# One attention stage of an eight-stage block: two half passes of 64 units become one pass of 128, with two heads in each transposing DMA and four unread matmuls behind each unit

## The chip, the cores and the metric

The kernel runs on one core of a Trainium2 chip. The metric is the time of the whole program on the device, in microseconds (us); all engines and the DMA queues of the core belong to it.

## The reference, cut to what matters

The program is a chain of four attention stages and four feed-forward stages, each behind a layer norm and with a residual add. The change is in the second attention, which has 16 heads of 16 channels, 1024 query rows (`x`) and 1024 context rows:

```python
q = (x @ Wq + bq) * 1/sqrt(16)
q, k = fq_sym(q, per row and head), fq_sym(k, per row and head)
v = fq_sym(v, per channel)
attn = softmax(q @ k.T)                 # per head, 1024 x 1024
attn = fq_unsigned(attn, per row)       # s = max/255; clip(round(attn/s), 0, 255) * s
x = x + (attn @ v) @ Wp + bp
```

The largest probability of a row becomes 255, so the quantised probability is the whole number round(255 * exp(score - top)), which fits in one byte; the divisor is the row's sum of exponentials. Keys, values and their scales are made in a prologue.

## The kernel before, in words

A tile is 128 query rows; there are 8 (NT), in two halves of 4 (HT). The stage `attention1` is called once for each half, and the norm, the projections and all buffers belong to the half. A unit is one head of one tile: 64 units to a half, 128 in all, head by head within a tile.

Each unit passes through this chain, with a ring of 3 places (NS) of two PSUM banks for its 128x1024 scores:

- PE, `scores` (L884): two 512-column matmuls over 48 rows. It waits until the exponential of three units before has read the place.
- DVE, `top_of` (L1016): maximum over the 1024 scores.
- POOL (L869): one number per row, bias = -scale * top + ln 255.
- ACT (L974): exp(scale * score + bias) as int16, and the row's sum (`den`).
- DVE, `to_bf16` (L1022): int16 to bf16, two units later (BACK).
- SP (L859): one DMA transpose of the 128x1024 bf16 tile, one for each unit.
- PE, `values` (L894): eight matmuls of 16 columns with the transposed probabilities as weights, six units later (LAG). The 16 heads of a tile fill columns 0 to 255 of bank 6.

Beside the units run four pieces of side work per tile, put at fixed heads h by the numbers SCALE_OUT, NEXT_Q, TURN_OUT, PROJECT, ADD, TURN_Q: the quantising of the next tile's queries (DVE, L1001 to L1009), their transposes (PE, L905) and copy (ACT, L956), and of the last tile the scaling by 1/den (DVE, L1026 and L1029), two transposes (PE, L914), two scaled copies (ACT, L962), the output projection (PE, L921) and the add to x (DVE, L1035). All four query projections of a half (PE, L929) are made ahead of its first unit, and so are its norm (L98 to L111, L120) and the bias adds (L994, L1042).

Each engine works through its own list in order; semaphores hold an instruction and all behind it on its engine. A half ends with a barrier, and the second half's norm starts behind it. `ffn1` follows, once for each half; its first instruction on DVE is the `bn_stats` at L98.

What a unit does on DVE, which is the engine of most waits, is these lines:

```python
dve.wait_ge(s_s, u + 1)
nc.vector.tensor_reduce(top[:, u % NA:u % NA + 1], m.two_banks[scores_at(u)][:, :], X, ALU.max).then_inc(s_top, 1)
...
dve.wait_ge(s_exp, u + 1)
nc.vector.tensor_copy(a[:, u % NA, :], a_int[:, u % NA, :]).then_inc(s_a, 1)
```

Of the kernel before, what the change touches and what calls it, by code (L numbers as in the profile page):

```python
# [77 lines left out]
class Norm:  # L78
# [17 lines left out]
    def vector(self, nc, dve, x):  # L96
        for j in range(HT):
            nc.vector.bn_stats(self.stats[:, j, :], x[:, j, :]).then_inc(self.s_stats, 1)  # L98
        dve.wait_ge(self.s_stats, HT)
        for j in range(HT):  # L100
            nc.vector.bn_aggr(self.moments[:, j, :], self.stats[:, j, :]).then_inc(self.s_moments, 1)  # L101
        dve.wait_ge(self.s_std, 1)
        nc.vector.reciprocal(self.rstd[:, :], self.std[:, :]).then_inc(self.s_rstd, 1)
        dve.wait_ge(self.s_rstd, 1)
        for j in range(HT):
            nc.vector.tensor_scalar(self.xn[:, j, :], x[:, j, :], self.moments[:, j, 0:1],  # L106
                                    self.rstd[:, j:j + 1], ALU.subtract, ALU.mult).then_inc(self.s_xn, 1)
# [679 lines left out]
def attention1(nc, sems, m, bank, half):  # L787

# [3 lines left out]
    NA = 6  # L795
    BACK = 2
    with ExitStack() as ctx:
        def sb(name, shape, dt=F32):
            return ctx.enter_context(nc.sbuf_tensor(f"{name}_{half}", shape, dt))

        norm = Norm(nc, ctx, sems, f"a1_{half}")
        xT = sb("a1_xT", [P, KD, HTOK])
        qf = sb("a1_qf", [P, HT, D])
        q_max = sb("a1_qmax", [P, HT, H1])
        q_scale = sb("a1_qscale", [P, HT, H1])
        q_neg = sb("a1_qneg", [P, HT, H1])
        q_inv = sb("a1_qinv", [P, HT, H1])
        q_int = sb("a1_qint", [P, HT, H1, QROWS], BF16)
        qT = sb("a1_qT", [P, H1 // 2, HTOK], BF16)
        top = sb("a1_top", [P, NA])  # L810
        bias = sb("a1_bias", [P, NA])
        a_int = sb("a1_probs_int", [P, NA, T], I16)
        den = sb("a1_den", [P, HT, H1])
        inv = sb("a1_inv", [P, HT, H1])
        a = sb("a1_probs", [P, NA, T], BF16)
        aT = sb("a1_probsT", [P, NA, NT, P], BF16)
        o = qf
        oT = xT

        s_xT = sems("a1_xT_psum")  # L820
        s_xT_sb = sems("a1_xT_sbuf")
        s_q = sems("a1_q_psum")
        s_qb = sems("a1_q_biased")
        s_chain = sems("a1_chain")
        s_zero = sems("a1_q_zeroed")
        s_qi = sems("a1_q_int")
# [6 lines left out]
        s_a = sems("a1_probs")  # L833
        s_aT = [sems(f"a1_probsT{i}") for i in range(NA)]
# [7 lines left out]
        units = [(h, j) for j in range(HT) for h in range(H1)]  # L842
        NU = len(units)

        SCALE_OUT, NEXT_Q, TURN_OUT, PROJECT, ADD, TURN_Q = 5, 8, 7, 9, 11, 12

        def scores_at(u):

            return (u + 1) % NS

        with nc.Block() as block:
            @block.sync
            def _(sp):

                for u in range(NU):
                    sp.wait_ge(s_a, u + 1)
                    if u >= NA:
                        sp.wait_ge(s_o, u - NA + 1)
                    sp.dma_start_transpose(aT[:, u % NA, :, :], a[:, u % NA, :]).then_inc(s_aT[u % NA], 16)  # L859

            @block.gpsimd
            def _(pool):
                nc.gpsimd.memset(q_int[:, :, :, 3 * N1:QROWS], 0.0).then_inc(s_zero, 1)

                for u, (h, j) in enumerate(units):
                    pool.wait_ge(s_top, u + 1)
                    if u >= NA:
                        pool.wait_ge(s_exp, u - NA + 1)
                    nc.gpsimd.tensor_scalar(bias[:, u % NA:u % NA + 1], top[:, u % NA:u % NA + 1], q_neg[:, j, h:h + 1], LN255,  # L869
# [1322 lines left out]
```

## Time and profile before

| What | us |
|---|---|
| median of 3 runs (lowest, highest) | 1180.21 (1177.17, 1185.05) |
| the profiled execution: its own time | 1182.29 |
| the profiled execution: its span | 1180.5 |
| of it, the stage: from its first DVE work to the first of `ffn1` | 212.42 to 485.09 |

The span is from the first instruction to the last; 1.8 us of the execution lie around it. A time in a row is counted from the span's start. Of one engine's instructions that follow one another without a wait, the next starts shortly before the recorded end of the last, so the distance between two starts is what one costs. TensorE's granted clock is given as a share: 1.00 is 2.4 GHz and 0.50 is 1.2 GHz.

### The profile page before, as it was taken

The numbers are of one execution on the slowest core, as the hardware profiler recorded it, in microseconds if no ns is written. First come the engines' busy times: TensorE is split into PE (matmuls) and PEld (weight loads), VectorE is DVE, ScalarE is ACT, GpSimd is POOL, SyncE is SP. The second block draws the span as 40 slices with busy tenths as digits, with TensorE's granted clock in tenths as the row PEclk, the third lists the DMA queues.
The fourth block names the chain that finished last, engine by engine and source line by source line (L and its number), as shares of the span: only waits on it lengthen the run. The fifth ranks groups of instructions, "written<-read, shape, count | busy, mean of one in ns | idle before, by whom it ended". The sixth has DMA issues, their size and how long they took to land. (4 is left out here: it accounts for less than half of the span.)

```text
span 1180.5 us, 16616 instructions
## 1 busy us (share of the span) xinstructions
PE 845.9 (72%) x6231; PEld 563.9 (48%) x6231; DVE 791.3 (67%) x1380; ACT 514.1 (44%) x748; POOL 67.3 (6%) x214
## 2 busy tenths in 40 slices
PE   6347876588857998374644799991247777899997
PEld 4337643323323332152533688881013333788886
DVE  5896556699958998376765544447526674478786
ACT  1755333477845787242421333433024445233332
POOL 1000000122211222000000000001000000000000
PEclk9567658755556555585865799996569999599999
DMA  9540000188854888200000000008740000211101
GB/s 336 119 114 1 1 1 0 21 151 154 155 93 78 154 153 148 41 1 1 1 1 0 1 1 1 1 1 95 176 54 2 3 3 3 67 41 44 52 28 36
DMA packets 174335, 68.77 MB, mean 58 GB/s; under 512 B 143152, under 2 KB 169904, under 8 KB 174256
## 3 DMA queue, kind: packets, MB, share of 16 engines
q1 hardware_dynamic: 173840, 67.58, 27.9%
q8 instruction: 50, 0.82, 0.3%
q14 instruction: 29, 0.24, 0.1%
q10 hardware_dynamic: 416, 0.13, 0.1%
HBM read 26.67 MB, written 7.41 MB: 29 GB/s over the span
## 5 line engine op out<-in xcount | busy, mean ns | idle before, releaser
L974 ACT ACTIVATE a_probs_int<-banks,a_bias,a_qscale 128x1024 int16<-128x1024 f32 x128 | 154.1, 1205 | 48.0 <-POOL a_bias L869 48.0
L1016 DVE TENSOR_REDUCE a_top<-banks 128x1 f32<-128x1024 f32 x128 | 155.4, 1216 | 12.8 <-PE banks L884 12.8
L884 PE MATMUL banks<-kT,a_qT 48*128 48x512 bf16 x256 | 127.9, 606 | 29.9 <-ACT a_probs_int L974 16.6
L1809 DVE TENSOR_REDUCE a_negtop<-banks 128x4 bf16<-128x1024 f32 x64 | 75.5, 1218 | 66.5 <-PE banks L1693 66.4
L1758 ACT ACTIVATE a_e<-banks 128x1024 f32<-128x1024 f32 x64 | 64.7, 1023 | 103.8 <-PE banks L1705 103.8
L894 PEld LDWEIGHTS banks<-v,a_probsT 128*128 128x128 bf16 x1024 | 37.5, 106 | 113.6 <-DMA a_probsT<-a_probs 65.1
L1693 PE MATMUL banks<-a_kop,a_qop 48*128 48x256 bf16 x256 | 28.8, 312 | 49.3 <-DMA a_qop<-q_parts_dram 33.9
L894 PE MATMUL banks<-v,a_probsT 128*128 128x16 bf16 x1024 | 49.1, 177 | 15.0 <-DMA a_probsT<-a_probs 14.9
L1547 DVE TENSOR_TENSOR f_hidden<-f_gelu,banks 128x512 f32<-128x512 f32 x32 | 22.0, 688 | 55.4 <-ACT f_gelu L1517 55.4
L869 POOL TENSOR_SCALAR a_bias<-a_top,a_qneg 128x1 f32<-128x1 f32 x128 | 47.2, 369 | 199.9 <-DVE a_top L1016 189.4
L2035 DVE SCALAR_TENSOR_TENSOR x<-banks,f_comb,x 128x256 f32<-128x256 f32 x128 | 55.5, 476 | 0.2 <-PE banks L1929 0.2
L1022 DVE CAST a_probs<-a_probs_int 128x1024 bf16<-128x1024 int16 x128 | 53.2, 415 | 2.1 <-ACT a_probs_int L974 2.1
L1904 PE MATMUL banks<-f_xT_high,f_w_high 128*128 128x512 f32 x136 | 54.3, 399 | 0.4 <-ACT f_score L1951 0.4
L1904 PE MATMUL banks<-f_xT_low,f_w_high 128*128 128x512 f32 x136 | 54.0, 397 | 0.0
L1904 PE MATMUL banks<-f_xT_high,f_w_low 128*128 128x512 f32 x136 | 53.6, 394 | 0.0
L1471 PE MATMUL banks<-f_xT_high,f_w_high 128*128 128x512 f32 x128 | 51.4, 401 | 1.2 <-DVE f_xT_low L1540 1.2
L1705 PE MATMUL banks<-a_qop,a_kop 49*128 49x256 bf16 x256 | 25.2, 284 | 37.3 <-DMA a_qop<-neg_top_dram 22.3
L1471 PE MATMUL banks<-f_xT_low,f_w_high 128*128 128x512 f32 x128 | 51.1, 399 | 0.0
L1471 PE MATMUL banks<-f_xT_high,f_w_low 128*128 128x512 f32 x128 | 50.8, 397 | 0.0
L1957 ACT ACTIVATE f_silu<-banks 128x512 f32<-128x512 f32 x34 | 20.4, 599 | 63.6 <-PE banks L1904 63.6
L1517 ACT ACTIVATE f_gelu<-banks 128x512 f32<-128x512 f32 x32 | 19.2, 599 | 59.1 <-PE banks L1471 59.1
L1982 DVE TENSOR_TENSOR f_h<-f_silu,banks 128x512 f32<-128x512 f32 x34 | 23.4, 687 | 28.6 <-ACT f_silu L1957 28.6
(297 smaller groups left out, 1940.6 us busy)
## 6 DMA issues: line engine op xcount, KB each, us to landing
f_w_raw<-in_L_ffn_experts_gate_up SPq DMA_DIRECT2D x16, 256.0 KB, 2.7
k_parts_dram<-c_parts SPq DMA_DIRECT2D x4, 768.0 KB
a_kop<-k_parts_dram SPq DMA_DIRECT2D x2, 1536.0 KB, 19.9
w2T<-in_L_ffn_w_gating SPq DMA_DIRECT2D x2, 1024.0 KB
a_probsT<-a_probs SPq DMA_TRANSPOSE x128, 3.3
f_w_raw<-in_L_ffn_experts_down SPq DMA_DIRECT2D x16, 128.0 KB, 2.7
q_parts_dram<-a_parts SPq DMA_DIRECT2D x4, 384.0 KB, 7.4
a_qop<-q_parts_dram SPq DMA_DIRECT2D x2, 768.0 KB, 10.3
```

The source lines that it names most:

```text
L869: nc.gpsimd.tensor_scalar(bias[:, u % NA:u % NA + 1], top[:, u % NA:u % NA + 1], q_neg[:, j, h:h + 1], LN255, ALU.mult, ALU.add).then_inc( ...
L884: mm = nc.tensor.matmul(bank[2 * scores_at(u) + c][:, :], qT[rows, h // 2, j * P:(j + 1) * P], m.kT[rows, h // 2, c * 512:(c + 1) * 512], ...
L894: mm = nc.tensor.matmul(bank[6][:, h * N1:(h + 1) * N1], aT[:, u % NA, c, :], m.v1[:, c, h * N1:(h + 1) * N1], start=(c == 0), stop=(c == ...
L974: nc.scalar.activation(a_int[:, u % NA, :], m.two_banks[scores_at(u)][:, :], ACT.Exp, bias=bias[:, u % NA:u % NA + 1], scale=q_scale[:, j, ...
L1016: nc.vector.tensor_reduce(top[:, u % NA:u % NA + 1], m.two_banks[scores_at(u)][:, :], X, ALU.max).then_inc(s_top, 1)
L1022: nc.vector.tensor_copy(a[:, u % NA, :], a_int[:, u % NA, :]).then_inc(s_a, 1)
L1471: mm = nc.tensor.matmul(bank[2 * gu + n % 2][:, :], left, right, start=(i == 0), stop=(i == len(ops) - 1))
L1693: mm = nc.tensor.matmul(bank[2 * (n % NB) + e_][:, qh * D:(qh + 1) * D], qop[rows, u, qh * P:(qh + 1) * P], kop[rows, u, :], start=True, s ...
L1758: nc.scalar.activation(e[:, i % NE, :, :, :].rearrange("p e c n -> p (e c n)"), m.two_banks[place["exp", i]][:, :], ACT.Exp, scale=N3 ** - ...
L1809: nc.vector.tensor_reduce(neg[:, row_of(i), :], m.two_banks[n % NB][:, :].rearrange("p (i n) -> p i n", n=D), X, ALU.max, negate=True).the ...
L1904: mm = nc.tensor.matmul(bank[2 * gu + n % 2][:, :], left, right, start=(i == 0), stop=(i == len(ops) - 1))
L2035: ins = nc.vector.scalar_tensor_tensor(m.x_all[:, t, :], out, comb[:, t, expert - 1:expert], m.x_all[:, t, :], ALU.mult, ALU.add)
```

## The change

- One call of `attention1` works through 128 units; the norm's statistics of both halves are taken at its start. There is no barrier and no restart in the middle.
- POOL makes the normalised x (L895), adds the output bias to x (L901), halves the query work of DVE (it makes the second and third copy of the rounded queries, L884, and the scale, L882), and turns each unit's transposed bytes into bf16 (L908, 1024 elements, every second byte of its input). It no longer makes the biases.
- DVE makes the bias itself right behind the maximum (L1093), waiting for its own maximum. Its int16 to bf16 cast is gone.
- ACT writes each exponential as a byte, every second byte of a 16-bit tile: the even unit the low bytes, the odd unit the high bytes. SP transposes the 16-bit tile once for each pair of units: 64 transposes for 128.
- The query projection is made per tile at head 7 of the tile before, with its bias added by a matmul of one row (L963). The transposed queries take a place of the score ring (`products`).
- PE runs four matmuls of 256 columns into the right half of bank 6 (`keep_clock`, L936) behind the values of each unit but the last of a tile. Nothing reads what they write.
- `values` comes ten units behind the scores (LAG), and the side work has other heads.

The diff, cut to its core:

```diff
@@ attention1, numbers and buffers
-    NS = 3
-    NA = 6
-    BACK = 2
+    NS = 3
+    NA = 4
+    NV = 3
+    NB = 6
+    LAG = 10
+    KEEP = 4
+    NU = NT * H1
+    PROJECT, ADD, TURN_X, PROJECT_Q, QUANTISE, SCALE_OUT, TURN_Q, TURN_OUT = 0, 1, 4, 7, 7, 10, 13, 14
+    REPEAT_Q = 2
...
@@ SP
-                for u in range(NU):
-                    sp.wait_ge(s_a, u + 1)
...
-                    sp.dma_start_transpose(aT[:, u % NA, :, :], a[:, u % NA, :]).then_inc(s_aT[u % NA], 16)
+                for k in range(NU // 2):
+                    sp.wait_ge(s_exp, 2 * k + 2)
...
+                    sp.dma_start_transpose(twoT[:, k % NA, :, :], two[:, k % NA, :]).then_inc(s_twoT[k % NA], 16)
@@ POOL
-                    nc.gpsimd.tensor_scalar(bias[:, u % NA:u % NA + 1], top[:, u % NA:u % NA + 1], q_neg[:, j, h:h + 1], LN255,
-                                            ALU.mult, ALU.add).then_inc(s_bias, 1)
+                def repeat_q(n):
+                    pool.wait_ge(s_qr, n + 1)
+                    nc.gpsimd.tensor_scalar(q_scale[:, n, :], q_scale4[:, n, :], 0.25, 1.0, ALU.mult, ALU.mult).then_inc(s_qs, 1)
+                    for i in range(1, 3):
+                        nc.gpsimd.tensor_copy(q_int[:, n % 2, :, i * N1:(i + 1) * N1], q_int[:, n % 2, :, 0:N1]).then_inc(s_qi, 1)
...
+                for u in range(NU):
+                    j, h = u // H1, u % H1
+                    k, e_ = u // 2, u % 2
+                    pool.wait_ge(s_twoT[k % NA], 16 * (k // NA + 1))
+                    if k >= NV:
+                        pool.wait_ge(s_o, u - 2 * NV + 1)
+                    nc.gpsimd.tensor_copy(aT[:, k % NV, e_, :, :].rearrange("p c q -> p (c q)"),
+                                          twoT[:, k % NA, :, :].rearrange("p c q -> p (c q)").bitcast(U8)
+                                          .rearrange("p (n two) -> p n two", two=2)[:, :, e_]).then_inc(s_a, 1)
+                    if h == REPEAT_Q and j + 1 < NT:
+                        repeat_q(j + 1)
@@ PE
+                def keep_clock():
+                    for _ in range(KEEP):
+                        nc.tensor.matmul(bank[6][:, D:2 * D], m.identb[:, :], m.v1[:, 0, :], start=True, stop=True)
...
                 def values(u):
...
-                    pe.wait_ge(s_aT[u % NA], 16 * (u // NA + 1))
+                    pe.wait_ge(s_a, u + 1)
...
+                    if h < H1 - 1:
+                        keep_clock()
@@ ACT
-                    nc.scalar.activation(a_int[:, u % NA, :], m.two_banks[scores_at(u)][:, :], ACT.Exp, bias=bias[:, u % NA:u % NA + 1],
+                    nc.scalar.activation(two[:, k % NA, :].bitcast(U8).rearrange("p (n two) -> p n two", two=2)[:, :, u % 2],
+                                         m.two_banks[place["s", u]][:, :], ACT.Exp, bias=bias[:, u % NB:u % NB + 1],
                                          scale=q_scale[:, j, h:h + 1], accum_out=den[:, j, h:h + 1]).then_inc(s_exp, 1)
@@ DVE
-                    nc.vector.tensor_reduce(top[:, u % NA:u % NA + 1], m.two_banks[scores_at(u)][:, :], X, ALU.max).then_inc(s_top, 1)
-                def to_bf16(u):
...
-                    nc.vector.tensor_copy(a[:, u % NA, :], a_int[:, u % NA, :]).then_inc(s_a, 1)
+                    nc.vector.tensor_reduce(top[:, at], m.two_banks[place["s", u]][:, :], X, ALU.max, negate=True).then_inc(s_top, 1)
+                    dve.wait_ge(s_top, u + 1)
...
+                    nc.vector.tensor_scalar(bias[:, at], top[:, at], q_scale[:, j, h:h + 1], LN255, ALU.mult, ALU.add).then_inc(s_bias, 1)
@@ program
-                for stage in (attention1, ffn1):
-                    sems = Sems(nc)
-                    for half in range(HALVES):
-                        m.take_half(half)
-                        stage(nc, sems.of_half(half), m, bank, half)
-                    sems.close()
+                sems = Sems(nc)
+                attention1(nc, sems, m, bank)
+                for half in range(HALVES):
+                    m.take_half(half)
+                    ffn1(nc, sems.of_half(half), m, bank, half)
+                sems.close()
```

The DVE's list in the middle of a tile, before (a_top is the maximum of a unit, a_probs its bf16 probabilities, a_qmax to a_qint the next tile's queries):

```order
L1005 TENSOR_SCALAR a_qinv<-a_qinv 128x16
L1006 TENSOR_SCALAR a_qneg<-a_qscale 128x16
L1007 TENSOR_TENSOR a_qf<-a_qf,a_qinv 128x256
L1009 TENSOR_SCALAR a_qint<-a_qf 128x16x16 x3
L1016 TENSOR_REDUCE a_top<-banks 128x1
L1022 CAST a_probs<-a_probs_int 128x1024
```

and at the same place now:

```order
L1089 TENSOR_REDUCE a_top<-banks 128x1
L1093 TENSOR_SCALAR a_bias<-a_top,a_qscale 128x1
L1071 TENSOR_REDUCE a_qmax<-banks 128x16
L1073 TENSOR_SCALAR a_qscale<-a_qmax 128x16
L1074 RECIPROCAL a_qinv<-a_qscale 128x16
L1077 TENSOR_TENSOR a_qf<-banks,a_qinv 128x256
L1081 TENSOR_SCALAR a_qint<-a_qf 128x16x16
L1089 TENSOR_REDUCE a_top<-banks 128x1
L1093 TENSOR_SCALAR a_bias<-a_top,a_qscale 128x1
```

The cast of 1024 numbers gives way to an operation on one number behind each maximum, and two small operations and two of the three roundings have left the query work.

PE's list of plain units before (kT and a_qT make scores, v and a_probsT values):

```order
L884 MATMUL banks<-kT,a_qT 128x512 x2
L894 MATMUL banks<-v,a_probsT 128x16 x8
L884 MATMUL banks<-kT,a_qT 128x512 x2
L894 MATMUL banks<-v,a_probsT 128x16 x8
L884 MATMUL banks<-kT,a_qT 128x512 x2
```

and now at head 7 of a tile (v and identb are the unread matmuls, bq and w1q the next tile's query projection):

```order
L929 MATMUL banks<-kT,a_qT 128x512 x2
L945 MATMUL banks<-v,a_probsT 128x16 x8
L936 MATMUL banks<-v,identb 128x256 x4
L963 MATMUL banks<-bq,ones 128x256
L965 MATMUL banks<-w1q,a_xT 128x256 x2
L929 MATMUL banks<-kT,a_qT 128x512 x2
```

Behind each unit's values stand four more matmuls ahead of the next scores, and once in a tile the projection stands there too.

POOL's list at the start of the stage now (a_ln_shift and the norm's parts make a_0_xn, the normalised x of the first half; a_probs_pairT is the transposed pair):

```order
L890 TENSOR_TENSOR a_ln_shift<-a_0_ln_moments,a_0_ln_rstd 128x4
L892 ISA
L892 TENSOR_SCALAR a_ln_shift<-a_ln_shift 128x4
L895 TENSOR_SCALAR a_0_xn<-x,a_0_ln_rstd,a_ln_shift 128x256
L882 TENSOR_SCALAR a_qscale<-a_qscale 128x16
L884 COPY a_qint<-a_qint 128x16x16 x2
L895 TENSOR_SCALAR a_0_xn<-x,a_0_ln_rstd,a_ln_shift 128x256 x3
L901 TENSOR_TENSOR x<-x,bp 128x1024
L890 TENSOR_TENSOR a_ln_shift<-a_1_ln_moments,a_1_ln_rstd 128x4
L892 TENSOR_SCALAR a_ln_shift<-a_ln_shift 128x4
L895 TENSOR_SCALAR a_1_xn<-x,a_1_ln_rstd,a_ln_shift 128x256 x4
L901 TENSOR_TENSOR x<-x,bp 128x1024
```

Before, POOL's list had one memset and then one bias operation for each unit; now twelve kinds of work stand ahead of its 128 casts.

## Rows read from the trace of the kernel before

**Rows 1.** The page, part 1: busy us, share of the span, instructions.

```profile
PE 845.9 (72%) x6231; PEld 563.9 (48%) x6231; DVE 791.3 (67%) x1380; ACT 514.1 (44%) x748; POOL 67.3 (6%) x214
```

**Rows 2.** Windows: us, busy (instructions), granted clock, DMA share, GB/s.

```profile
229.00:345.00 116.00, 93.52 (x678) 33.05 (x678) 103.24 (x165) 86.55 (x139) 23.32 (x64) 0.50 0.83 146
345.00:364.00 19.00, 11.85 (x42) 8.18 (x42) 10.66 (x33) 4.70 (x6) 0.95 (x1) 0.64 0.01 1
```

**Rows 3.** Groups by form, 214 to 485 us (busy us, mean ns | idle before).

```profile
L1016 DVE TENSOR_REDUCE a_top<-banks 128x1 f32<-128x1024 f32 x128 | 155.4, 1216 | 12.8 <-PE banks L884 12.8
L974 ACT ACTIVATE a_probs_int<-banks,a_bias,a_qscale 128x1024 int16<-128x1024 f32 x128 | 154.1, 1205 | 48.0 <-POOL a_bias L869 48.0
L884 PE MATMUL banks<-kT,a_qT 48*128 48x512 bf16 x256 | 127.9, 606 | 29.9 <-ACT a_probs_int L974 16.6 <-ACT a_qT L956 8.2
...
L929 PE MATMUL banks<-w1q,a_xT 128*128 128x256 f32 x32 | 11.9, 553 | 1.6 <-DVE a_xT L1039 1.6
```

**Rows 4.** Timeline of the steady part (start us, us, engine, line).

```profile
289.90 0.24 DVE L1026 RECIPROCAL a_inv<-a_den 128x16 f32<-128x16 f32 x1
...
290.51 1.21 DVE L1016 TENSOR_REDUCE a_top<-banks 128x1 f32<-128x1024 f32 x1
...
291.50 1.03 PE L884 MATMUL banks<-kT,a_qT 48*128 48x512 bf16 x2
...
291.98 1.22 DVE L1016 TENSOR_REDUCE a_top<-banks 128x1 f32<-128x1024 f32 x1
...
292.46 0.38 PE L894 MATMUL banks<-v,a_probsT 128*128 128x16 bf16 x8
...
293.11 0.41 DVE L1022 CAST a_probs<-a_probs_int 128x1024 bf16<-128x1024 int16 x1
```

**Rows 5.** Groups, DVE in the next stage, 485 to 560 us: a pointer operand.

```profile
L1232 DVE TENSOR_SCALAR f_gscale<-f_amax,w_scale 128x4 f32<-128x4 f32 x2 | 0.5, 229 | 0.1
```

**Rows 6.** Timeline of the first half's start and the second half's end.

```profile
214.60 0.18 DVE L103 RECIPROCAL a_ln_rstd<-a_ln_std 128x4 f32<-128x4 f32 x1 [0.36 <-ACT a_ln_std L111]
...
222.39 0.42 DVE L1001 TENSOR_REDUCE a_qmax<-a_qf 128x16 f32<-128x256 f32 x1
...
223.55 0.17 DVE L1006 TENSOR_SCALAR a_qneg<-a_qscale 128x16 f32<-128x16 f32 x1
...
224.22 0.70 DVE L1009 TENSOR_SCALAR a_qint<-a_qf 128x256 bf16<-128x256 f32 x3
...
227.41 3.48 DVE L1016 TENSOR_REDUCE a_top<-banks 128x1 f32<-128x1024 f32 x3 [1.50 <-PE banks L884]
...
470.74 1.21 DVE L1016 TENSOR_REDUCE a_top<-banks 128x1 f32<-128x1024 f32 x1
...
479.52 0.42 DVE L1029 TENSOR_TENSOR a_qf<-banks,a_inv 128x256 f32<-128x256 f32 x1 [5.16 <-PE banks L894]
...
485.09 1.41 DVE L98 BATCH_NORM_STATS2 f_ln_stats<-x 128x6 f32<-128x256 f32 x4 [1.15 <-PEq L68]
```

**Rows 7.** Groups on POOL over the whole span.

```profile
L1639 POOL COPY a_values<-ctxT 128x32 f32<-128x32 f32 x64 | 10.8, 223 | 160.8 <-PE banks L1728 160.8
L863 POOL MEMSET a_qint<- 128x1024 bf16 x2 | 1.9, 952 | 219.9 <-POOLq L68 208.8 <-POOLq L851 11.1
```

**Rows 8.** One line's instructions: L275 on POOL's queue.

```profile
L275 POOLq MODIFY_POOL_CONFIG  x2: 12/12/13, 3.2 to 3.3; - x2
```

**Rows 9.** Timeline of POOL's first bias operations and the DVE beside them.

```profile
229.86 0.27 POOL L869 TENSOR_SCALAR a_bias<-a_top,a_qneg 128x1 f32<-128x1 f32 x1 [0.85 <-DVE a_top L1016]
...
230.81 0.41 DVE L1022 CAST a_probs<-a_probs_int 128x1024 bf16<-128x1024 int16 x1
230.99 0.37 POOL L869 TENSOR_SCALAR a_bias<-a_top,a_qneg 128x1 f32<-128x1 f32 x1 [0.86 <-DVE a_top L1016]
```

**Rows 10.** Windows: the heads of attention3.

```profile
880.00:1000.00 120.00, 92.64 (x1418) 46.81 (x1414) 74.83 (x74) 59.74 (x60) 7.60 (x48) 0.97 0.01 3
```

**Rows 11.** The page, its part 6: issue to landing, us.

```profile
a_probsT<-a_probs SPq DMA_TRANSPOSE x128, 3.3
```

More of the change, by code:

```diff
@@ new lines, in attention1 @@
+        norms = [Norm(nc, ctx, sems, f"a1_{half}") for half in range(HALVES)]
+        root = sb("a1_sqrt_warm", [P, 1])
+        shift = sb("a1_ln_shift", [P, HALVES, HT])
+        xT = sb("a1_xT", [P, 2, KD, P])
+        q_max = sb("a1_qmax", [P, NT, H1])
+        q_scale4 = sb("a1_qscale4", [P, NT, H1])
+        q_scale = sb("a1_qscale", [P, NT, H1])
+        q_inv = sb("a1_qinv", [P, NT, H1])
+        qf = sb("a1_qf", [P, D])
+        q_int = sb("a1_qint", [P, 2, H1, QROWS], BF16)
+        qT = sb("a1_qT", [P, 2, H1 // 2, P], BF16)
@@ L832, in attention1 @@
         s_exp = sems("a1_exp")
[L833 to L834 removed]
+        s_twoT = [sems(f"a1_pairT{i}") for i in range(NA)]
+        s_a = sems("a1_probsT")
         s_o = sems("a1_out")
@@ L841, in attention1 @@
         s_x = sems("a1_x")
[L842 to L849, printed above, removed]
+        left, right = bank[7][:, 0:D], bank[7][:, D:2 * D]
         with nc.Block() as block:
@@ new lines, in _ @@
+                for u in range(NU):
+                    j, h = u // H1, u % H1
[8 more added lines that the diff above has]
+                        repeat_q(j + 1)
@@ new lines, in project_q, with turn_q @@
+                def project_q(n):
+                    pe.wait_ge(s_xT_sb, n + 1)
+                    nc.tensor.matmul(right, m.ones[0:1, :], m.bq1[0:1, :], start=True, stop=False)
+                    for k in range(KD):
+                        mm = nc.tensor.matmul(right, xT[:, n % 2, k, :], m.w1q[:, k, :], start=False, stop=(k == KD - 1))
+                    mm.then_inc(s_q, 1)
+                def turn_q(n, tile):
+                    free_banks(n)
+                    pe.wait_ge(s_zero, 1)
+                    pe.wait_ge(s_qi, 2 * (tile + 1))
@@ L927, in _ @@
[L927 to L942 removed]
+                turn_x(0)
@@ new lines, in _ @@
+                project_q(0)
+                for n, (kind, i) in enumerate(products):
+                    if kind == "q":
+                        turn_q(n, i)
+                    else:
+                        scores(n, i)
+                        if i >= LAG:
+                            values(i - LAG)
+                        j, h = i // H1, i % H1
+                        if h == TURN_X and j + 1 < NT:
+                            turn_x(j + 1)
+                        if h == PROJECT_Q and j + 1 < NT:
+                            project_q(j + 1)
```

276 lines of the change are left out of this document (140 added, 136 removed).

## The prediction, as made before the run

> **What bounds the kernel now.** I read the page first. Over the whole program no engine is full: PE 72%, DVE 67%, ACT 44%, POOL 6% [rows 1]. These are averages over stages, so the windows of this stage come next. In the first half's units (229 to 345 us) DVE is busy 103.2 of 116 us, PE 93.5, ACT 86.6, and TensorE's granted clock is 0.50, its lower level of 1.2 GHz [rows 2]. The reader should see that DVE comes first, and that the 19 us from 345 to 364 are a restart: all engines are mostly idle there while the second half makes its norm, projection and first queries [rows 2].
>
> The groups give the prices: the maximum takes 1216 ns on DVE, the exponential 1205 ns on ACT, a 512-column matmul 606 ns [rows 3]. The timeline shows the cadence: maxima start at 290.51 and 291.98, which is 1.47 us apart, with a cast starting 1.13 us behind the second maximum, so a cast costs 0.34 us [rows 4]. Two maxima queued behind DVE's other work never wait long for PE (12.8 us in 128) [rows 3]. DVE is the bound of the units; its side work is added to it, and head, restart and tail stand beside it.
>
> **The change, part by part.** I add up the stage from the reciprocal of the first norm (214.60) to the first work of `ffn1` (485.09): 270.5 us before [rows 6].
>
> *Head.* Before, the first maximum starts at 227.41, 12.8 us after 214.60 [rows 6]. Now: three POOL operations (product, negation, one normalised tile) with their waits. The bias operation on one number takes 0.27 us and a memset of 1024 elements 0.95, so 0.4, 0.45 and 0.65 us, 1.5 together [rows 7, 9]. Then two transposes and a 256-column copy, an estimated 1.2. The projection of one tile is an eighth of 11.9 us, 1.49, and half as much again for the bias row: 2.2 [rows 3]. Quantising: before 1.83 us from 222.39 to 224.22, less two operations at 0.21 that are gone, plus one rounding (0.21): 1.6 [rows 6]. POOL's scale and two copies of 256: 1.3, by the same two POOL rows. Transposes, copy and first scores as before, about 2.4. With waits 10.7 us, so 2.1 less. The code load that the changed list has ahead of POOL's negation I take at nothing, since an IOTA follows the one that the trace has without a gap that shows: two records of 12 ns [rows 8]. Its upper bound from this trace is large: the load ahead of the bias operations had all the time until 229 to hide in, some 15 us. The Trainium skill (GPSIMD Engine Reference, Instruction dispatch) puts the first call to freshly loaded code at about 6 us; no run here shows that, and by it the forecast would be 1158.
>
> *Units.* The maximum stays. Behind it stands the bias operation, waiting for its own engine: 0.04 us as between linked operations, and then 0.23 us, since an operation on 4 numbers with a pointer operand takes 229 ns [rows 5]; the next maximum starts about 0.08 before its end, as the 0.70 us of three roundings show [rows 6]. So 1.216 + 0.04 + 0.15 = 1.40 us for 1.47. Bounds: no pointer cost, 1.34; no overlap, 1.49. 128 units: 179.2 us. ACT needs 1.2 us a unit start to start, and writing single bytes I take at the price of int16 (nearest row); it has 0.2 us to spare. The ring of three places turns once in exponential 1.3, scores 1.03, maximum and bias 1.5, gaps 0.15: 4.0 us, or 1.33 per unit at the lower clock and less at the higher. SP issues half as many transposes.
>
> *DVE's side work.* Per tile 1.6 (quantising) and 0.61 (scaling, from 289.90 to 290.51) [rows 4], and 0.33 for the add: 7 times the first two and 6 times the third, 17.7 us.
>
> *POOL.* It gets 128 casts of 1024 bytes, spread by two. The trace has none. The nearest rows are the memset of 1024 at 952 ns and copies of 32 numbers at 223 ns [rows 7]: fixed part of the copy plus the memset's slope gives 1.05 us; with the gap 1.1 per unit. From below it can't beat 0.95. From above, if all of the copy's 223 ns were per element, it would be 7 us. I take 1.1, the row of the same size. POOL begins when the first pair has landed (about 232.6, after the exponentials of two units and 3.3 us [rows 11]) and the result is needed at unit 10, 239. It then runs 1.1 in 1.7 and is hidden. It is no longer hidden from 1.64 us per unit on: 232.6 + 128 x 1.64 + 9 (query copies) + 5 (what follows the last values) reaches the forecast's end.
>
> *PE.* Four matmuls of 256 columns per unit. At the lower clock two score matmuls issue in 2 x 0.43 us (1.03 less 0.606), the four others in another 0.86, and the eight values in about 0.25: 1.95 us [rows 3, 4]. At the higher clock it is about 1.05, which DVE's 1.40 hides. In the heads of attention3 the clock is 0.97 while PE is busy 92.6 of 120 us with short matmuls and waits for DVE in between [rows 10]; here, at nearly the same busy share, it is 0.50 [rows 2]. So the busy share does not tell, and more columns per unit is what attention3 has. I expect the higher clock with lapses. A clock of 0.97 is 6% at the lower level; I take 10% of 220 us, 22 us or 11 units that cost 0.55 more: 6 us.
>
> *New waits.* The projection stands in PE's list at head 7 behind scores, values and the unread four; DVE's quantising waits for it about 1 us, and with DVE wait all maxima. The turned queries take a place of the ring, so for two or three units the exponentials feed DVE through two places: about 1 us more. Seven tiles x 2 = 14 us. DVE against POOL on memory: a POOL bias operation takes 0.27 us alone and 0.37 beside DVE's cast [rows 9], so they do hold each other up; for the small query operations 3 us in all.
>
> *Tail.* Before, from the end of the last maximum (471.95) to the scaling 7.6 us, and from there 5.6 to `ffn1` [rows 6]. Now exponential 1.4, landing 3.3 [rows 11], two POOL casts 2.2, values 0.4: 7.3; and 4.6 behind it with the projection at the higher clock: 11.9.
>
> *Sum.* 10.7 + 179.2 + 17.7 + 14 + 3 + 6 + 11.9 = 242.5 us for 270.5: 28.0 less. The profiled execution took 1182.3, so 1154.3 for it; the median of the runs is 2.1 lower: **1152**. Most of the gain is the restart that is gone, since the units themselves lose only 0.07 us each.
>
> **The rivals.**
>
> *POOL becomes the bound; slower.* Place: L908, in the middle of the chain from landing to values. The end would be 246.8 + 128 p, p being POOL's time per unit. It equals the present end (485.1) at p = 1.86 us; above that the kernel is slower. If a cast costs two and a half times the memset's slope (a read, a conversion, a write), p is 2.3, the stage ends 56 us later: 1236. For it: POOL has never read 1024 numbers in this trace. Against: the memset row and the small fixed part. At p between 1.64 and 1.86 the time lies between 1152 and 1180. The Trainium skill (GPSIMD Engine Reference, Elementwise — side-by-side cycle accounting) gives 1.8 cycles per element for a tight loop and 2.6 with two inputs, at 1.2 GHz: an estimate of 1.7 to 2.4 us per cast. Its section on engine selection calls one input roughly line-rate, which is the forecast's price; only the run decides.
>
> *The clock stays at the lower level.* Then PE's 1.95 us x 16 and about 6 us of side matmuls bound a tile: 37.2 us, 298 for eight in place of 220: 50 us above before, 1230. For it: 0.50 through the whole of the units now [rows 2]. Against: PE would then never pause, and rows 10.
>
> *The bias operation waits for POOL.* It is short but stands 128 times in DVE's list. If it has to wait out a POOL cast (busy 60% of the time, half of 1.05 left), that is 0.3 us per unit, 39 us in all: 1191. For it: rows 9. Against: the maximum beside the same POOL operations shows no such stretch.
>
> *The side work stalls more.* Five us per tile in place of two: 21 more, 1173, and the change is hardly to be told from none.
>
> **How the numbers follow.** Forecast 0.56; POOL over 1.86 us 0.12, POOL in between 0.05; lower clock 0.10; bias operation 0.08; stalls 0.09. The low end is all bounds in favour: 1.34 per unit (-8) and half the stalls (-7): 1138. The high end takes in the stalls and the bias rival: 1195; what lies above it is the slow POOL and the low clock, about 0.2. The forecast's own range is 1138 to 1168. A measurement of this kernel tells about 1% from no change. Faster by over 1% (below 1168): 0.66; within 1%: 0.13; slower: 0.21.
>
> **What would show it.** In the changed profile: maxima 1.40 us apart in plain units; POOL's cast near 1.05 us and POOL waiting for landings, not values for POOL; a granted clock above 0.9 between 240 and 440 us; waits of DVE for L965 of about 1 us once a tile; a first maximum at about 225 us and `ffn1` starting near 457. It is wrong if PE waits for L908 in most units, if the clock there is 0.5 to 0.8, if L1093 takes 0.5 us, or if the projection holds DVE for more than 2 us.

## The result, and the profile after

The changed kernel takes 1231.7 us (median of 4 runs, 1227.88 to 1233.92); the kernel before, run beside it, 1182.12 (4 runs, 1177.17 to 1185.05). The ratio is 1.041, with a 95% interval of 1.039 to 1.044: slower by about 50 us, where 1152 was forecast. The profiled execution has a span of 1232.0 us, 51.5 more than before.

The page's first part for the changed kernel, to be held against [rows 1] (busy us, share of the span, instructions):

```profile
PE 919.6 (75%) x6721; PEld 606.3 (49%) x6727; DVE 766.0 (62%) x1322; ACT 513.6 (42%) x753; POOL 166.9 (14%) x251
```

PE is busy 74 us longer, DVE 25 us less. DVE has been relieved, and the time went up. The windows of the stage say why; columns as in [rows 2]: busy us of PE, PE's weight loads, DVE, ACT and POOL, then the granted clock.

```profile
229.00:345.00 116.00, 106.16 (x613) 42.78 (x614) 73.38 (x117) 67.57 (x108) 52.80 (x59) 0.50 0.30 55
346.00:359.00 13.00, 12.29 (x127) 6.23 (x123) 10.70 (x18) 7.93 (x13) 7.17 (x10) 1.00 0.32 62
359.00:380.00 21.00, 18.19 (x113) 8.15 (x114) 13.56 (x23) 14.37 (x23) 10.14 (x10) 0.51 0.32 61
380.00:397.00 17.00, 13.49 (x132) 6.54 (x130) 14.46 (x26) 10.81 (x18) 10.02 (x12) 1.00 0.37 57
397.00:499.00 102.00, 97.17 (x594) 41.47 (x594) 60.71 (x95) 56.08 (x90) 41.99 (x45) 0.50 0.30 53
```

In the same 116 us as in [rows 2], DVE is busy 73.4 us where it was 103.2, and PE 106.2 where it was 93.5: the bound has moved to PE. The clock is at its lower level for 133 us without a break (from 212.6 to 345.7), though PE is busy 106 of the 116 us of this window. Between the first maximum and the last (227.2 to 524.4, 297.2 us) it stands at 1.00 in three phases of 14 to 17 us, 44 us in all, or 0.15 of the stretch.

The timeline of plain units at the lower clock (start us, us, engine, line; in brackets the idle time ahead and what ended it):

```profile
258.01 1.03 PE L929 MATMUL banks<-kT,a_qT 48*128 48x512 bf16 x2
258.19 0.21 DVE L1093 TENSOR_SCALAR a_bias<-a_top,a_qscale 128x1 f32<-128x1 f32 x1
258.44 1.21 ACT L1045 ACTIVATE a_probs_pair<-banks,a_bias,a_qscale 128x1024 uint8<-128x1024 f32 x1 [0.85 <-DVE a_bias L1093]
...
258.97 0.38 PE L945 MATMUL banks<-v,a_probsT 128*128 128x16 bf16 x8
259.08 1.23 DVE L1089 TENSOR_REDUCE a_top<-banks 128x1 f32<-128x1024 f32 x1 [0.67 <-PE banks L929]
...
259.21 1.01 PE L936 MATMUL banks<-v,identb 128*128 128x256 bf16 x4
...
260.16 1.03 PE L929 MATMUL banks<-kT,a_qT 48*128 48x512 bf16 x2
```

PE's starts are 258.01, 258.97, 259.21, 260.16: scores 0.96, values 0.24, the four unread matmuls 0.95, together 2.15 us from scores to scores with no gap in between. DVE's maximum waits 0.67 us for PE in every such unit, and ACT 0.85 us for DVE. The same place 90 us later, at the higher clock:

```profile
347.30 0.60 PE L936 MATMUL banks<-v,identb 128*128 128x256 bf16 x4
347.30 1.21 DVE L1089 TENSOR_REDUCE a_top<-banks 128x1 f32<-128x1024 f32 x1
...
347.83 0.60 PE L929 MATMUL banks<-kT,a_qT 48*128 48x512 bf16 x2
...
348.57 0.60 PE L936 MATMUL banks<-v,identb 128*128 128x256 bf16 x4
348.68 1.21 DVE L1089 TENSOR_REDUCE a_top<-banks 128x1 f32<-128x1024 f32 x1
```

There maxima start 1.38 us apart with no wait, the cadence that was forecast (1.40). Of the 127 distances between maxima 42 are 2.15 and 39 are 1.38 (21 of these in the phases at 1.00; the others are the first units, before any unread matmul, and the units whose scores lie ready behind a wait). Nearly all the rest stand beside the side work.

The waits between 240 and 500 us (us in total, times, longest):

```profile
POOL a_probsT L908 <- PE banks L945: 89.7, 70, 2.8
DVE a_top L1089 <- PE banks L929: 56.7, 68, 1.5
...
DVE a_qmax L1071 <- PE banks L965: 26.8, 7, 5.0
```

DVE waits for scores in 68 units and for the query projection once in each tile, up to 5.0 us. POOL waits for PE to use up the transposed tiles: its casts are early, not late.

The groups that answer to [rows 3] and to the prices of the prediction (busy us, mean ns | idle before):

```profile
L1045 ACT ACTIVATE a_probs_pair<-banks,a_bias,a_qscale 128x1024 uint8<-128x1024 f32 x128 | 154.5, 1207 | 122.6 <-DVE a_bias L1093 119.8
L1089 DVE TENSOR_REDUCE a_top<-banks 128x1 f32<-128x1024 f32 x128 | 156.2, 1220 | 65.2 <-PE banks L929 65.1
L908 POOL CAST a_probsT<-a_probs_pairT 128x1024 bf16<-128x1024 uint8 x128 | 131.9, 1040 | 126.2 <-PE banks L945 99.9
...
L936 PE MATMUL banks<-v,identb 128*128 128x256 bf16 x480 | 109.1, 374 | 0.0
...
L1093 DVE TENSOR_SCALAR a_bias<-a_top,a_qscale 128x1 f32<-128x1 f32 x128 | 27.4, 214 | 4.5
```

And the two ends of the stage, in DVE's timeline, for [rows 6]:

```profile
215.19 0.18 DVE L105 RECIPROCAL a_ln_rstd<-a_ln_std 128x4 f32<-128x4 f32 x1 [0.36 <-ACT a_ln_std L120]
...
227.21 1.22 DVE L1089 TENSOR_REDUCE a_top<-banks 128x1 f32<-128x1024 f32 x1 [4.29 <-PE banks L929]
...
524.38 1.23 DVE L1089 TENSOR_REDUCE a_top<-banks 128x1 f32<-128x1024 f32 x1 [1.10 <-PE banks L929]
...
537.97 1.41 DVE L98 BATCH_NORM_STATS2 f_ln_stats<-x 128x6 f32<-128x256 f32 x4 [0.32 <-PEq L867]
```

The stage now takes 12.0 us to the first maximum, 298.4 from there to the end of the last (525.61), and 12.4 of tail: 322.8 us, for 270.5 before and 242.5 forecast. Of the 80 us by which that misses, 78.5 are in the middle part, for which the forecast had 219.9.

### The profile page after: what moved, and what is told of

Its sections match the earlier page's. It is cut to its first block and busy times, and to the rows that moved or that the text cites. A ratio compares the mean times of both kernels' runs of the same rounds, so it can differ in the third digit from the quotient of the medians.

```text
span 1232.0 us, 17379 instructions
## 1 busy us (share of the span) xinstructions
PE 919.6 (75%) x6721; PEld 606.3 (49%) x6727; DVE 766.0 (62%) x1322; ACT 513.6 (42%) x753; POOL 166.9 (14%) x251
## 5 line engine op out<-in xcount | busy, mean ns | idle before, releaser
L1045 ACT ACTIVATE a_probs_pair<-banks,a_bias,a_qscale 128x1024 uint8<-128x1024 f32 x128 | 154.5, 1207 | 122.6 <-DVE a_bias L1093 119.8
L908 POOL CAST a_probsT<-a_probs_pairT 128x1024 bf16<-128x1024 uint8 x128 | 131.9, 1040 | 126.2 <-PE banks L945 99.9
L929 PE MATMUL banks<-kT,a_qT 48*128 48x512 bf16 x256 | 117.8, 566 | 17.2 <-ACT a_probs_pair L1045 15.9
L936 PE MATMUL banks<-v,identb 128*128 128x256 bf16 x480 | 109.1, 374 | 0.0
L936 PEld LDWEIGHTS banks<-v,identb 128*128 128x128 bf16 x480 | 48.3, 120 | 12.0
L929 PEld LDWEIGHTS banks<-kT,a_qT 48*128 48x128 bf16 x256 | 15.7, 104 | 64.8 <-ACT a_probs_pair L1045 32.4
```

What stands on the lines that cost most here:

```text
L908: nc.gpsimd.tensor_copy(aT[:, k % NV, e_, :, :].rearrange("p c q -> p (c q)"), twoT[:, k % NA, :, :].rearrange("p c q -> p (c q)").bitcast(U8)
L929: mm = nc.tensor.matmul(bank[2 * (n % NS) + c][:, :], qT[rows, j % 2, h // 2, :], m.kT[rows, h // 2, c * 512:(c + 1) * 512], start=True, s ...
L936: nc.tensor.matmul(bank[6][:, D:2 * D], m.identb[:, :], m.v1[:, 0, :], start=True, stop=True)
L1045: nc.scalar.activation(two[:, k % NA, :].bitcast(U8).rearrange("p (n two) -> p n two", two=2)[:, :, u % 2], m.two_banks[place["s", u]][:, ...
```

## The experiments

Each single run stands beside the kernel before, run on the same chip: median 1181.74 (12 runs) for the first four, 1182.24 (7 runs) for the next four, 1182.60 (7 runs) for the last two.

### The dose: no, two and eight unread matmuls

```diff
-    KEEP = 4
+    KEEP = 0
```

> The changed kernel without the unread matmuls (none instead of four behind each unit). Theory A (at the lower clock PE's 2.15 us a unit, half of a microsecond to 0.86 of it the unread matmuls, is the bound): plain units fall to DVE's 1.38 us although the clock stays at 0.50, a tile to about 29 us, and the time to 1155 to 1175 us, faster than before the change. Rival B (the one-pass structure is slow by itself: waits in PE's order, POOL in the chain, the ring shared with the turned queries): plain units stay near 2 us and the time above 1200 us.

> Two unread matmuls instead of four. Theory A with the clock staying low: cold units cost 2.15 - 0.43 = 1.72 us, a cold tile about 35.5 us, in all about 1215 us, and the granted clock stays 0.50 nearly throughout. Theory C (the unread matmuls are what gives the phases at full clock): fewer or none of these phases, which gives back part of the saving. Rival B: like the changed kernel, 1232 us.

> Eight unread matmuls instead of four. If the clock stays low all the same, a unit costs about 3.0 us and the time is about 1380 us. If more columns per unit do raise the clock to full, a unit costs 1.5 us, the stage is shorter than with four, and the time is 1180 to 1210 us. In between, the share of the stage at full clock tells.

Measured: without unread matmuls 1175.31 us (9 runs), ratio to before 0.9945 (0.992 to 0.997), so half a per cent faster than before; with two 1203.82 (1 run); with eight 1285.82 (1 run); with the change's four 1231.7. The same stretch (229 to 345) of the three, as windows, in the order none, two, eight:

```profile
229.00:345.00 116.00, 101.16 (x640) 38.07 (x638) 91.17 (x149) 84.95 (x136) 65.66 (x73) 0.50 0.38 69
```

```profile
229.00:345.00 116.00, 105.28 (x644) 37.15 (x644) 81.67 (x132) 72.08 (x116) 57.96 (x66) 0.50 0.32 60
```

```profile
229.00:345.00 116.00, 105.71 (x789) 56.32 (x788) 70.58 (x113) 64.34 (x103) 50.40 (x56) 0.71 0.32 55
```

With none and with two the clock is 0.50 through all the units; with eight it is at 1.00 in four phases of 17 to 24 us, a quarter of the 350.6 us between the first and the last maximum. DVE's busy time, which counts maxima, falls with the dose. A plain unit at the lower clock takes 1.38 us with none (DVE's own cadence; PE's scores start 1.28 apart), 1.72 with two, 2.15 with four and 3.00 with eight. Counted from PE's 1.28 that is 0.44 for two, 0.43 for two more, 0.85 for four more. So the unread matmuls cost the whole of their time, 0.21 us each, as soon as PE's own 1.28 is filled up to DVE's 1.38. Even at the higher clock eight of them make a unit 1.72 us. They explain 56 of the 80 us by which the change missed the forecast (1231.7 less 1175.3); what keeps the kernel without them from 1152 comes below. Not all that was expected of the three came: the tile without unread matmuls is 31.5 us and not 29, and its 1175.3 lies at the upper end of the range; two gave 1203.8 for about 1215; and with eight a unit at the higher clock is 1.72 us and not 1.5.

### The unread matmuls alone, in the kernel before

```diff
                     mm.then_inc(s_o, 1)
+                    if h < H1 - 1:
+                        for _ in range(4):
+                            nc.tensor.matmul(bank[6][:, D:2 * D], m.identb[:, :], m.v1[:, 0, :], start=True, stop=True)
```

> The kernel before with the same four unread matmuls behind each unit but a tile's last, and nothing else changed. Theory A: PE's cold unit of 2.15 us takes the place of DVE's 1.47, about 0.7 us x 100 units and more at the side work: 1250 to 1290 us, less where the clock rises. Rival B (the matmuls are hidden in any structure, the new structure is at fault): about 1182 us.

Measured: 1212.21 us (1 run), 30 more than before. Its window and three rows of its timeline:

```profile
229.00:345.00 116.00, 109.46 (x836) 46.28 (x836) 100.22 (x158) 82.40 (x132) 22.36 (x61) 0.68 0.75 134
```

```profile
251.62 1.03 PE L884 MATMUL banks<-kT,a_qT 48*128 48x512 bf16 x2
...
252.69 1.23 DVE L1019 TENSOR_REDUCE a_top<-banks 128x1 f32<-128x1024 f32 x1 [0.59 <-PE banks L884]
...
253.76 1.03 PE L884 MATMUL banks<-kT,a_qT 48*128 48x512 bf16 x2
```

The cadence at the lower clock is the same 2.15 us (253.76 less 251.62; 33 of the distances between maxima), and 1.47, DVE's own, at the higher. So the loss does not need the one pass, the bytes or POOL's casts. The clock is at the higher level more often here (0.68 for 0.50 in this window, 0.26 for 0.15 of the time from first to last maximum) and the cost is 30 us instead of 56. Expected were 1250 to 1290 us if the clock stayed low. Why the clock rises more often with the same unread matmuls stays open.

### The same columns with other weights

```diff
-                        nc.tensor.matmul(bank[6][:, D:2 * D], m.identb[:, :], m.v1[:, 0, :], start=True, stop=True)
+                        nc.tensor.matmul(bank[6][:, D:2 * D], m.v1[:, 1, 0:P], m.v1[:, 0, :], start=True, stop=True)
```

> The changed kernel with its four unread matmuls, but with quantised values as the weights in place of the identity, which is nearly all zeros. Theory F (the unread matmuls fail to raise the clock because of what they multiply): the share of the units' stretch at full clock rises well above the 0.15 of the changed kernel and the time falls below 1200 us. Theory A alone (they take 0.86 us of PE's list at the lower clock whatever they multiply): the cadence of 2.15 us at the lower clock, a share of 0.1 to 0.2, and 1225 to 1240 us.

Measured: 1233.07 us (1 run). The window:

```profile
229.00:345.00 116.00, 107.56 (x649) 43.95 (x650) 72.96 (x116) 65.44 (x105) 51.31 (x57) 0.51 0.30 55
```

The distances between maxima are those of the changed kernel, tile by tile (42.4, 35.0, 34.6, 42.4 us). The clock is at 1.00 for 0.15 of the stretch, as with the identity. It does not matter that the identity is nearly all zeros; the theory that the data in the weights decides falls.

### Where the kernel without them loses the rest

In the kernel without unread matmuls the middle part takes 239.7 us (first maximum 221.81, last 460.27 and 1.2), where 128 units at 1.38 are 176.6 and DVE's side work 17.7 (7 times 1.62 and 0.62, 6 times 0.34). 45 us are left over, for which the forecast had 17 (two per tile, and three in all). Of a steady tile's 31.5 us, 6.26 lie between the maxima around the quantising, 3.26 between the first two of the next tile, and 2.54 where the turned queries take a place of the ring. DVE and PE at the first of these, rows of both engines' timelines, by start:

```profile
289.60 1.22 DVE L1089 TENSOR_REDUCE a_top<-banks 128x1 f32<-128x1024 f32 x1
290.85 0.21 DVE L1093 TENSOR_SCALAR a_bias<-a_top,a_qscale 128x1 f32<-128x1 f32 x1
294.24 0.42 DVE L1071 TENSOR_REDUCE a_qmax<-banks 128x16 f32<-128x256 f32 x1 [3.17 <-PE banks L965]
...
295.65 0.29 DVE L1081 TENSOR_SCALAR a_qint<-a_qf 128x256 bf16<-128x256 f32 x1
295.86 1.22 DVE L1089 TENSOR_REDUCE a_top<-banks 128x1 f32<-128x1024 f32 x1
```

```profile
290.98 1.22 PE L963 MATMUL banks<-bq,ones 1*128 1x256 f32 x2
292.12 2.08 PE L965 MATMUL banks<-w1q,a_xT 128*128 128x256 f32 x4
294.13 1.03 PE L929 MATMUL banks<-kT,a_qT 48*128 48x512 bf16 x2
```

PE begins the projection at 290.98, just as DVE ends its last bias operation (291.06) and has nothing more to do, and needs 3.15 us for its six f32 matmul instructions. One unit of scores lies ready all that time (PE made it at 289.70), but its maximum stands behind the quantising in DVE's list; the next unit's scores come only at 294.13. This wait is half of the account. The other half is in what each engine has to do in a steady tile, from its first maximum to the next tile's, here for the kernel before and for this one:

```profile
282.56:310.13 27.57, 24.70 (x177) 8.80 (x177) 26.77 (x44) 21.94 (x37) 5.94 (x16) 0.50 0.86 150
```

```profile
279.22:310.71 31.49, 28.02 (x189) 10.76 (x185) 24.55 (x41) 22.40 (x37) 17.22 (x20) 0.50 0.35 68
```

Before, DVE has more to do (26.8 us of 27.6, PE 24.7). Now it is PE, even without unread matmuls: 28.0 us of 31.5 at the lower clock, against DVE's 24.6, since the query projection with its bias row (3.15 us) now stands in the tile. So 3.5 of the 6.9 us by which the tile exceeds DVE's work are PE's longer list, and the other 3.4 are PE's own waits: 0.35 at the turned queries, and behind the late quantising these two:

```profile
298.71 1.03 PE L929 MATMUL banks<-kT,a_qT 48*128 48x512 bf16 x2 [1.95 <-ACT a_probs_pair L1045]
...
300.85 0.36 PE L945 MATMUL banks<-v,a_probsT 128*128 128x16 bf16 x8 [1.11 <-DVE a_out L1102]
```

The expectations below call the wait of DVE theory D and PE's full list rival E. Three experiments act on this, all without unread matmuls; a single run can't tell a few us (the nine of the kernel without them go from 1166.1 to 1178.5), so the distances in the traces are the firmer measure.

**Later on DVE.** The quantising moves two heads behind the projection.

```diff
-    PROJECT, ADD, TURN_X, PROJECT_Q, QUANTISE, SCALE_OUT, TURN_Q, TURN_OUT = 0, 1, 4, 7, 7, 10, 13, 14
-    REPEAT_Q = 2
+    PROJECT, ADD, TURN_X, PROJECT_Q, QUANTISE, SCALE_OUT, TURN_Q, TURN_OUT = 0, 2, 4, 7, 9, 10, 13, 14
+    REPEAT_Q = 4
```

> As the kernel without unread matmuls (1175 us, 31.5 us a tile), but DVE quantises at head 9 instead of 7, POOL repeats at head 4 and the add stands at head 2. Theory D (what is left above the forecast is DVE waiting for the 3.3 us of projection matmuls in PE's list, 3.2 us a tile at that place and 1.5 at the add): two more maxima cover part of the wait, a tile costs 29 to 30 us and the time is 1162 to 1168 us. Rival E (PE's own list is full at the lower clock, 16 x 1.28 us plus about 7.3 us of side matmuls, so moving DVE's work changes little): a tile stays above 30.5 us and the time above 1168 us.

Measured: 1175.82 us (1 run), no gain, and the expectation of the theory that DVE's waiting at the projection is the loss missed. The 6.26 us and a plain 1.38 became 4.21 and 3.00, 0.4 less: the tile is 31.2 us for 31.5. DVE no longer waits for the projection, but it waits for the scores that PE makes behind it. Rival E had expected just this (a tile above 30.5 us, a time above 1168).

**Less work for PE.** The one-row matmul that adds the query bias is left out, so that this kernel's queries lack their bias.

```diff
-                    nc.tensor.matmul(right, m.ones[0:1, :], m.bq1[0:1, :], start=True, stop=False)
```

> As the kernel without unread matmuls, but without the one-row matmul that adds the query bias (the bias is left out of the computation). Theory D: the wait of DVE for the projection shrinks by the matmul's issue time, about 1.1 us a tile, seven tiles and the head: 1166 us, with 5.2 us in place of 6.26 at that place. If the wait is not PE's list but the x copy or POOL, nothing changes.

Measured: 1166.80 us (1 run), 8.5 less. The distance at the quantising falls from 6.26 to 5.02 us, in 7 tiles 8.7 us: PE's list gives back its 1.2 us in full. That is what theory D had forecast, and a full list (E) would give it back too.

**Shorter pieces.** The bias row and the two halves of the projection stand behind heads 6, 7 and 8; the transposes of the normalised x come a head earlier (3), and the other numbers are those of the later quantising.

```diff
-                        if h == PROJECT_Q and j + 1 < NT:
-                            project_q(j + 1)
+                        if PROJECT_Q <= h < PROJECT_Q + 3 and j + 1 < NT:
+                            project_q(j + 1, h - PROJECT_Q)
```

> As the kernel without unread matmuls, but the three parts of the query projection stand behind three different units (heads 6, 7, 8), the turned x one head earlier, quantising at head 9, repeating at 4, the add at 2. Theory D: no block in PE's list is longer than 1.2 us more than a unit and the ring covers most of it: a tile costs 27.5 to 28.5 us, the time is 1150 to 1158 us. Rival E: the tile is bounded by PE's total of about 27.8 us plus waits, 29 to 30 us, and the time 1160 to 1168 us.

Measured: 1166.35 us (4 runs), ratio 0.987 (0.984 to 0.989). Against the kernel with the later quantising 1.38 and 4.21 us become 2.20 and 2.33, the tile is 30.1 for 31.2. A steady tile of each, the later quantising first:

```profile
283.18:314.36 31.18, 28.03 (x189) 10.75 (x185) 24.38 (x42) 22.30 (x37) 17.30 (x20) 0.50 0.36 68
```

```profile
281.14:311.28 30.14, 28.06 (x189) 10.45 (x185) 24.48 (x41) 22.31 (x37) 17.34 (x20) 0.50 0.37 71
```

PE's work is the same 28.0 us in both; what the cut gives back is 1.1 us of PE's waiting. So the length of one block in PE's list costs something of its own. But theory D had expected 27.5 to 28.5 us a tile and 1150 to 1158; E's 1160 to 1168 came, with a tile of 30.1 for its 29 to 30. The tile can't come below PE's 28.0 us at this clock, however the list is cut. (The turned x also moved by a head here, so the cut is not quite the only change.)

### A version that beats both

Without unread matmuls, with the query bias added on DVE (one operation of 0.42 us) in place of PE's bias row, both projections in two pieces each, the quantising at head 9, the add at 3 and POOL's query work at 4.

```diff
+                    link(nc.vector.tensor_tensor(qb[:, :], right, m.bq1[:, :], ALU.add))
...
-                        if h == PROJECT_Q and j + 1 < NT:
-                            project_q(j + 1)
+                        if PROJECT_Q <= h < PROJECT_Q + 2 and j + 1 < NT:
+                            project_q(j + 1, h - PROJECT_Q)
...
-                        if h == PROJECT and j > 1:
-                            project(j - 2)
+                        if PROJECT <= h < PROJECT + 2 and j > 1:
+                            project(j - 2, h - PROJECT)
```

> A candidate to beat both: no unread matmuls, DVE adds the query bias (0.42 us a tile more on DVE, 1.1 less on PE), both projections split over two units each, quantising at head 9, the add at 3. Theory D and E both expect it below 1165 us: D by shorter blocks (about 1150 us), E by PE's smaller total of 26.7 us a tile (about 1155 us).

Measured: 1160.56 us (4 runs), ratio to before 0.982 (0.979 to 0.985). Its window, and DVE at the place of the projection:

```profile
229.00:345.00 116.00, 104.49 (x668) 36.07 (x668) 99.37 (x163) 90.07 (x144) 70.97 (x77) 0.50 0.40 73
```

```profile
291.48 1.21 DVE L1096 TENSOR_REDUCE a_top<-banks 128x1 f32<-128x1024 f32 x1
...
293.59 1.23 DVE L1096 TENSOR_REDUCE a_top<-banks 128x1 f32<-128x1024 f32 x1 [0.65 <-PE banks L930]
```

DVE is busy 99.4 us for the 91.2 of the first experiment, at the same clock of 0.50. At the query projection the longest wait is 0.65 us where it was 3.17, and a tile takes 29.6 us for 31.5. Its tile:

```profile
279.50:309.14 29.64, 27.11 (x187) 9.69 (x183) 24.90 (x42) 22.30 (x37) 17.34 (x20) 0.50 0.41 72
```

Again PE has the most to do, 27.1 us against DVE's 24.9. The bias row's work on PE is gone. Cutting the output projection in two gave nothing: the first three distances of a tile, with the add among them, are 2.41, 2.33 and 1.72 us, 6.5 together, where they were 3.26, 1.72 and 1.38, 6.4 together, with that projection whole. The time, 1160.6, is above what D (about 1150) and E (about 1155) had for it, and below their common 1165. The tile is still 2.0 us more than one of the kernel before (27.6); but the 27.8 us between the last maximum of its first half and the first of its second are saved, and from the first maximum to the last this version takes 225.7 us where before took 243.3.

**More room for POOL.** In that version PE waits for POOL's casts; with values twelve units behind and a fourth transposed buffer:

```diff
-    NV = 3
+    NV = 4
...
-    LAG = 10
+    LAG = 12
```

> As the candidate with split projections and the bias on DVE (1160.6 us), but values twelve units behind the scores in place of ten, and four pairs of bf16 probabilities in place of three. If POOL's casts in the chain from landing to values hold up PE (it is named as the releaser of 52 us of PE's waits in the candidate's units), those waits shrink and the time falls by 5 us or more, to about 1155 us. If they only fill time in which PE would wait for DVE anyway, the time stays within 3 us of 1160.

Measured: 1163.39 us (4 runs), ratio 0.983 (0.980 to 0.987), the same within the intervals. The waits of PE's weight loads for POOL between 240 and 460 us, ahead and then with more room:

```profile
PEld banks L946 <- POOL a_probsT L909: 59.4, 55, 3.0
```

```profile
PEld banks L946 <- POOL a_probsT L909: 46.1, 54, 2.2
```

They fall by 13 us and the tile stays at 29.6 us: POOL's casts do not set the time there, as the second of the two expectations had it.

## Why the prediction was wrong

**The step that failed** is "I expect the higher clock with lapses", and with it the term of 6 us in PE's paragraph. The forecast let PE's work per unit hide behind DVE's 1.40 us, because at the higher clock it would be 1.05. The clock was at the lower level for 0.85 of the stretch, where a unit of PE is 2.15 us, and PE became the bound of the units. The prediction had named this among the signs of being wrong: a granted clock of 0.5 to 0.8. The rival of the lower clock gave 298 us for the units and 1230 for the kernel, at a chance of 0.10; measured were 298.4 and 1231.7. That it came so close is partly luck, as three of its parts differ: a unit at the lower clock takes 2.15 us, not 1.95 (the scores 0.96 and the four unread matmuls 0.95, for 0.86 each; the values 0.24 for 0.25); three phases at the higher clock gave some of that back; and the stalls are larger.

The reasoning behind the step is what to look at. I had one row in which a busy PE held 0.97 [rows 10] and one in which it held 0.50 [rows 2], saw that the busy share did not separate them, and put the difference down to columns per unit. No row tested that. With none and two unread matmuls the higher clock never came, with four for 0.15 and with eight for 0.25 of the stretch, and with four in the kernel before it came more often than with four in the changed one. The two rows differ in more than that, too: of attention3's 92.6 busy us, 62.4 are f32 matmuls of 256 columns, while in the units before 87.5 of 93.5 are bf16 matmuls of 512 and of 16 columns. No run tried these differences. The Trainium skill (TensorE: Matmul & The Clock Gate, What's actually happening) has the clock follow how busy PE has been recently; read plainly, that would put a PE with 106 us of work in 116 at 2.4 GHz, and this trace, at 0.50 over the whole window, does not agree. What decides it here stays open: the runs exclude the zeros in the weights, show that a full list is not enough (busy 97 of 102 us at 0.50, from 397 to 499), and show a larger share at 1.00 with more unread matmuls.

**The term that was mis-sized** is the new waits: 14 us, with 3 for POOL against DVE. The kernel without unread matmuls shows 45 us, 28 more, and this is why it reads 1175 and not 1152. The forecast priced PE by the unit and never added its side work up: in a steady tile PE has 28.0 us to do at the lower clock, where the forecast's own tile was 24.9 us of DVE and 2 of waits. So about half of the excess is PE's longer list, at the lower clock (at the higher one PE is faster: four unread matmuls take 0.53 us there, 347.30 to 347.83, for 0.95); the rest is waiting. I had taken 1 us for the projection; it is 3.2 us of waiting, over the 2 us that the prediction gave as a sign of being wrong. There too the clock is only part: in the changed kernel's two tiles where the projection fell into a phase at 1.00, 5.03 us lie between the maxima around it, less 1.38 and 1.62 of quantising 2.0 us of waiting. The cut-up projection shows that the length of one block counts, with 1.1 us a tile. The output projection at the head of a tile, which the forecast did not price at all, costs 1.5 us more (3.26 us between the first two maxima, for 1.38 and 0.34 of add), and that did not shrink when it was cut in two. How much of the excess is waiting that a better order could save, the runs do not show; PE's 28.0 us are a floor for this list at this clock.

**The terms that held.**

- Maximum and bias: 1.38 us per unit for 1.40. The bias operation takes 214 ns beside POOL's casts, so the rival in which it waits for POOL is false.
- POOL's cast: 1040 ns for 1.05 us, against bounds of 0.95 and 7. The rival of POOL as the bound, at 0.12 in the worse case, is false; it is PE that POOL waits for. The Trainium skill (GPSIMD Engine Reference, Engine selection) calls one input roughly line-rate, and the run agrees; of its cycle accounting (Elementwise — side-by-side cycle accounting) the 1.8 and 2.6 cycles per element, by which I had estimated 1.7 to 2.4 us, do not hold for this cast. That section also gives 1.03 cycles for a loop that only its port bounds, which I had passed over: an estimate of 0.88 us for 1024 elements, which fits the 1.04 measured with its fixed part.
- ACT writing every second byte: 1207 ns for 1205 with int16. It costs nothing here.
- Head: 12.0 us for 10.7. The first tile's projection with its bias row takes 3.2 us (1.14 and 2.08) at the lower clock, for 2.2 forecast. The code load ahead of POOL's negation, taken at nothing, shows none, and nothing of the 6 us that the prediction gives beside it: the negation starts 0.29 us after the start of the operation ahead of it (215.45 and 215.74).
- Tail: 12.4 us for 11.9.
- The restart in the middle is gone, as forecast; in the version that wins that is what the gain comes from.

**The sum again, with what was measured:** 12.0 + 176.6 (units at DVE's cadence) + 17.7 (DVE's side work) + 45 (PE's longer list and the waits) + 59 (unread matmuls, 298.4 less 239.7) + 12.4 = 323 us for 322.8. In the forecast's terms, 53 us are the clock and the unread matmuls, 28 the new waits, and the rest nets to about nothing. (Two slips in the prediction change little: its side work adds up to 17.5 and not 17.7, and the units gain the 0.07 us each that it says they lose.)

## What to carry to other kernels

Work that is put on an engine to change its clock is real work: price it first at the clock that the trace shows now, and let the forecast rest on that. Here PE had 0.1 us to spare in a unit of 1.38, and each unread matmul of 256 columns asked for 0.21. When an engine takes side work into its list, add up the whole list of a tile for each engine, not only the unit: here PE came to 28.0 us against DVE's 24.6, and the bound had moved before the first unread matmul. Cutting a long block in that list saves some waiting (1.1 us a tile here), but not the list itself.

## What the hardware showed that was not expected

- The granted clock stayed at 0.50 for 133 us while PE's list had no gaps in plain units, and through all the units of the kernel without unread matmuls (PE busy 101 of 116 us). With eight unread matmuls per unit the clock rose in phases of 17 to 24 us and then stayed at 0.50 for 177 us, in units of the same form.
- POOL reads 1024 bytes at a stride of two and writes bf16 in 1040 ns, near its memset of 1024 elements before (952 ns) [rows 7]. Its add of two inputs of 1024 f32 takes 2342 ns.
- DVE's operation on one number with a pointer operand takes 212 to 216 ns in all 128 cases, beside POOL's casts too; POOL's own small operation had gone from 0.27 to 0.37 us beside DVE's cast [rows 9].
